# Recurrent attention with experts on eight cores: another order of all engines, weight transfers gated by matmul steps, taps kept with the constants

**Trace summary.** The page is one execution under the profiler, slowest core; times in us unless marked ns, Lnnn a source line. Parts: engine busy times, 40 slices in busy tenths (PEclk is TensorE's granted clock), DMA queues, the critical chain, the costliest instruction groups (busy, mean ns, idle before and its releaser), DMA issues.

```text
span 491.3 us, 23790 instructions; the slowest of 8 cores (479.3 to 491.3 us)
## 1 busy us (share of the span) xinstructions
PE 423.9 (86%) x9877; PEld 310.1 (63%) x9877; DVE 324.9 (66%) x1081; ACT 308.5 (63%) x682; POOL 139.9 (28%) x267
## 2 busy tenths in 40 slices
...
DMA packets 19836, 28.35 MB, mean 58 GB/s; under 512 B 1936, under 2 KB 9360, under 8 KB 19728
## 3 DMA queue, kind: packets, MB, share of 16 engines
...
## 4 chain that ended last, share of the span: by engine, by line
PE 56%; ACT 19%; issue 12%; DVE 10%; DMA 1%; POOL 0%; ACTq 0%; DVEq 0%
PE FB L468 7%; ACT L1287 6%; PE LV L525 6%; PE FB L460 5%; PE CHB L619 4%; PE IA L553 4%; PE IA L575 4%; PE CHB L607 3%; PE FB L651 3%; PE CHB L626 3%; PE ACC L659 3%; PE FB L453 2%; ACT Tf L1395 2%; PE LV L511 2%; DVE KpQ L927 1%
## 5 line engine op out<-in xcount | busy, mean ns | idle before, releaser
L1598 POOL TENSOR_TENSOR kq<-kq,tot 128x256 f32<-128x256 f32 x96 | 63.9, 666 | 170.3 <-PE LV L525 128.6
L1287 ACT ACT_TABLE_LOAD x74 | 94.9, 1283 | 2.0 <-PEq L1733 0.7
L927 DVE TENSOR_TENSOR KpQ<-KpQ,tot 128x320 f32<-128x320 f32 (+1 forms) x96 | 58.6, 611 | 3.2 <-PE LV L525 2.9
L525 PE MATMUL LV<-KpQ,kq 128*32 128x16 f32 (+1 forms) x2560 | 40.6, 193 | 10.7 <-issue 5.2
L1418 ACT ACTIVATE U<-CHB,scal 128x128 f32<-128x128 f32 x64 | 23.3, 365 | 41.0 <-PE CHB L619 40.5
L525 PEld LDWEIGHTS LV<-KpQ,kq 128*32 128x32 f32 x2560 | 31.3, 117 | 24.4 <-issue 15.7
L860 DVE SCALAR_TENSOR_TENSOR act_v<-FB,wpc,act_v 128x511 f32<-128x511 f32 (+2 forms) x48 | 35.3, 736 | 5.8 <-ACT act_v L1331 5.4
L553 PEld LDWEIGHTS IA<-T,Bs 32*32 32x32 f32 x2048 | 24.4, 112 | 23.1 <-issue 16.0
L468 PE MATMUL FB<-xT,wpc 128*128 128x512 f32 x64 | 38.0, 699 | 1.0 <-ACT lz L1295 1.0
L1378 ACT ACTIVATE Ws<-IA 128x64 f32<-128x64 f32 x64 | 14.3, 223 | 38.4 <-PE IA L553 38.0
L651 PE MATMUL FB<-xT,gu 128*128 128x128 f32 x256 | 35.4, 289 | 2.9 <-DVE kq L852 2.3
...
## 6 DMA issues: line engine op xcount, KB each, us to landing
...
```

The lines of the kernel that those rows point to most:

```text
L525: m = mm(packed(small_lv(u)[block_of(b), at:at + n * HT], n, s), k[:, c, b, :], seconds(q[:, c:c + n, b, :], s), start=True, stop=True)
L927: tt(q, q, by.to_broadcast([P, (EXT - lo) // (2 * s), s]), ALU.mult).then_inc(sig(f"queries{l}", u), 1)
L1287: ac.preload_act_table_set(name)
L1598: tt(k, k, by.to_broadcast([P, hi // (2 * s), s]), ALU.mult).then_inc(sig(f"keys{l}", u), 1)
```

**Starting point.**

- median of 3 runs (lowest, highest): 491.8 us (490.2, 498.67)
- the profiled execution's own time: 493.05 us
- its span, slowest of 8 cores (all: 479.3 to 491.3): 491.3 us
- TensorE busy, matmuls: 423.9 us (86%), 9877
- TensorE weight loads busy: 310.1 us (63%)
- VectorE busy: 324.9 us (66%), 1081
- ScalarE busy: 308.5 us (63%), 682
- GpSimd busy: 139.9 us (28%), 267
- chain that ended last: PE 56%, ACT 19%, issue 12%, DVE 10%, DMA 1%
- mean granted TensorE clock, die 0, die 1: 0.901, 0.897
- transfers: 28.35 MB

**Computes.**

```python
# B=2, T=512, HID=256, H=16 heads, D=128, CONV_K=4; 64 experts, INNER=64, TOP_K=8
xn = layernorm(x)
def short_conv(x, w):                      # 4 taps along the tokens, then silu
    y = sum(pad(x)[:, j:j + T, :] * w[None, None, :, j] for j in range(4))
    return silu(y)
q = l2norm(short_conv(xn @ Wq, conv_q_w)) * D ** -0.5
k = l2norm(short_conv(xn @ Wk, conv_k_w))
v = short_conv(xn @ Wv, conv_v_w)
g = -exp(A_log) * softplus(xn @ Wfa @ Wfb + dt_bias)
beta = sigmoid(xn @ Wb)
def step(S, inp):                          # one token, for each head
    S = S * exp(gt)[..., :, None]
    u = (vt - einsum('bhk,bhkv->bhv', kt, S)) * bt[..., None]
    S = S + kt[..., None] * u[..., None, :]
    return S, einsum('bhk,bhkv->bhv', qt, S)
o = scan(step)                             # over 512 tokens
s = (rmsnorm(o, o_norm_w) * sigmoid(xn @ Wga @ Wgb)) @ Wo
W = softmax over the top 8 of (xn @ gate_w.T), 0 elsewhere
inter = silu(gate) * up * W                # gate, up: xn @ gu_w of every expert
ffn = sum over experts (inter @ dp_w) + sigmoid(xn @ sh_gate1_w.T) * shared expert
out = x + s * silu(ffn)
```

**Modification.** All engines get another order of the same steps. In the old order a unit's expert products come soon after that unit's convolutions; in the new one expert 0's come behind unit 3's `turn_k`, and the last ones among the state steps of unit 15. The k projection and the decay of a unit now come ahead of its v projection. The transfers have another order too, and most of them name a TensorE step behind which they begin. The convolution taps move from the last columns of each unit's projection weights into the constants, loaded once; the wait of the second half of the projection weights for the convolutions of two units before falls away. The parts of the new order left out are of the same kind.

```diff
@@ -33,12 +33,13 @@
 EXPERTS, INNER = 64, 64
 PAIRS = EXPERTS // 2
 PPU = PAIRS // HEADS
-WPC = 8 * P + 3 * TAPS
+WPC = 8 * P
 NORM_EPS, LN_EPS = 1e-6, 1e-5
 NEG_BIG = -3.0e38
 TOT_AT = [0] + [sum(EXT >> n for n in range(1, l)) for l in range(1, LEV + 1)]
 NMASK = SMALL_LEV * NC * HT + NC * TILE
-NCONST = P + 4 + 2 * HEADS + 1
+TAP_AT = P + 4 + 2 * HEADS + 1
+NCONST = TAP_AT + HEADS * 3 * TAPS
 DIAG_AT = NX * HT
 WIDE_AT = DIAG_AT + TILE
 OUT_AT = P
@@ -69,7 +70,7 @@
         BI = P + 4
         dt_bias = consts[:, BI:BI + HEADS]
         a_log = consts[:, BI + HEADS:BI + 2 * HEADS]
-        onorm = consts[:, BI + 2 * HEADS:NCONST]
+        onorm = consts[:, BI + 2 * HEADS:TAP_AT]
         mask_sb = sb("mask", P, NMASK)
         mask = mask_sb[:, 0:SMALL_LEV * NC * HT].rearrange("p (l c t) -> p l c t", l=SMALL_LEV, c=NC)
         ident32s = mask_sb[:, SMALL_LEV * NC * HT:NMASK].rearrange("p (c t) -> p c t", c=NC)
@@ -320,8 +321,8 @@
             return wpc[:, u % 2, n * P:(n + 1) * P]
 
         def tap_of(u, n, j):
-            at = 8 * P + n * TAPS + j
-            return wpc[:, u % 2, at:at + 1]
+            at = TAP_AT + (u * 3 + n) * TAPS + j
+            return consts[:, at:at + 1]
 
         def totals(u, l):
 
@@ -368,10 +369,7 @@
                 begin_behind(begin)
                 for step in ("project_z", "project_k1", "project_v1", "project_q"):
                     after(sp, step, u - 2)
-                if h == 1:
-                    for step in ("conv_k3", "conv_v3", "conv_q3"):
-                        after(sp, step, u - 2)
-                cols = slice(0, 4 * P) if h == 0 else slice(4 * P, WPC)
+                cols = slice(h * 4 * P, (h + 1) * 4 * P)
                 sp.dma_start(wpc[:, u % 2, cols], wproj[u * P:(u + 1) * P, cols]).then_inc(d_wp[u % 2], 16)
 
             def load_gate_up(e, a, begin=None):
@@ -412,27 +410,50 @@
                 sp.dma_start(wsd_sb, wsh_down).then_inc(d_pw, 16)
                 sp.dma_start(mask_sb[:, :], masks).then_inc(d_mask, 16)
 
-            load_projections(0, 1); load_prologue(); load_gate_up(0, 1); load_projections(0, 0); load_down(0)
-            load_down(1); load_projections(1, 0); load_gate_up(1, 1); load_projections(1, 1); load_down(2)
-            load_gate_up(0, 0); load_gate_up(2, 1); load_projections(2, 1); route_out(); load_projections(2, 0)
-            load_gate_up(1, 0); spread_routes(0); load_gate_up(3, 1); load_projections(3, 1); load_down(3)
-            load_projections(3, 0); load_gate_up(2, 0); spread_routes(7); load_down(4); load_gate_up(4, 1)
-            spread_routes(1); load_projections(4, 1); spread_routes(4); spread_routes(6); load_projections(4, 0)
-            load_projections(5, 0); load_out(0); spread_routes(3); load_out(1); load_gate_up(3, 0)
-            load_gate_up(5, 1); load_projections(5, 1); spread_routes(5); load_gate_up(4, 0); load_out(2)
-            load_projections(6, 0); load_gate_up(6, 1); load_down(5); load_projections(6, 1); load_projections(7, 0)
...
+            load_projections(0, 1); load_prologue(); load_projections(0, 0); load_out(0); load_projections(1, 0)
+            load_projections(2, 0); load_projections(1, 1); load_projections(2, 1, ("level0", 0))
+            load_out(1, ("project_k0", 1)); load_out(2, ("project_k0", 1)); load_gate_up(0, 0, ("project_z", 2))
+            load_gate_up(0, 1, ("project_v0", 1)); load_down(0, ("project_v1", 1))
+            load_projections(3, 0, ("project_q", 2)); load_projections(3, 1, ("project_q", 2))
+            load_gate_up(1, 0, ("old2", 0)); load_gate_up(1, 1, ("level3", 1)); load_gate_up(2, 0, ("level5", 1))
+            load_gate_up(2, 1, ("project_v1", 2)); load_projections(4, 0, ("inv_t1", 2))
+            load_projections(4, 1, ("inv_t1", 2)); route_out(); load_down(1, ("project_v1", 3))
+            load_projections(5, 0, ("project_k0", 4)); load_projections(5, 1, ("inv_t4", 2))
+            spread_routes(0, ("project_q", 4)); spread_routes(1, ("inv_t6", 2)); load_out(3, ("grow1", 2))
+            load_down(2, ("grow1", 2)); spread_routes(2, ("project_z", 5)); spread_routes(3, ("inv_w3", 3))
...
+            load_gate_up(13, 0, ("inv_t6", 13)); load_gate_up(13, 1, ("turn_v", 14))
+            load_gate_up(14, 0, ("expert_down", 10)); load_down(13, ("project_v1", 15))
+            load_gate_up(14, 1, ("out_project", 12)); load_out(15, ("expert_up", 12))
+            load_gate_up(15, 0, ("inv_w2", 15)); load_gate_up(15, 1, ("expert_gate", 13))
+            load_down(14, ("inv_t4", 15)); load_down(15, ("turn_k", 15))
             sp.wait_ge(end_v, END_OUT)
             sp.dma_start(out, xn[:, 3, :]).then_inc(d_out, 16)
             sp.wait_ge(d_out, 16)
@@ -712,133 +733,132 @@
 
             pe.wait_ge(pro_a, PA_GA)
 
-            project_z(0, fresh=True); project_q(0); project_v(0, 0, ("plus_z", 0)); project_v(0, 1)
-            project_k(0, 0, ("gate_plus", 0)); project_k(0, 1); beta_mm(); route_turn()
-            expert_gate_up(0, 0, ("conv_k3", 0)); expert_gate_up(0, 1); norms(0); level(0, 0)
-            project_q(1, ("expert_hidden", 0), fresh=True); turn_v(0, ("conv_v3", 0)); shared_down(); level(0, 1)
-            inv_w(0, 1); level(0, 2); project_z(1, ("copy_v", 0)); level(0, 3); inv_t(0, 1)
-            project_v(1, 0, ("plus_z", 1)); project_v(1, 1); inv_w(0, 2); level(0, 4); inv_t(0, 2)
...
-            project_q(11, ("copy_k", 9), fresh=True); turn_o(8); inv_w(9, 6); norms(10); inv_t(9, 6); level(10, 1)
-            solve(9, 0); turn_v(10, ("conv_v3", 10)); inv_w(10, 1); grow(9, 0); level(10, 2); inv_t(10, 1)
-            old(9, 1); project_z(11, ("copy_v", 10)); solve(9, 1); project_k(11, 0, ("gate_plus", 11))
-            project_v(11, 0, ("plus_z", 11)); grow(9, 1); inv_w(10, 2); level(10, 3); inv_t(10, 2); old(9, 2)
-            project_v(11, 1); level(10, 4); inv_w(10, 3); solve(9, 2); level(10, 5); grow(9, 2); inv_t(10, 3)
-            project_k(11, 1); old(9, 3); level(10, 6); inv_w(10, 4); solve(9, 3); inv_t(10, 4); read_out(9)
-            out_project(8); turn_k(10, ("conv_k3", 11)); inv_w(10, 5); inv_x(10); inv_t(10, 5)
-            expert_gate_up(10, 0, ("copy_k", 10)); project_z(12, ("conv_v3", 11), fresh=True); expert_gate_up(10, 1)
...
-            inv_t(15, 3); old(14, 3); inv_w(15, 4); solve(14, 3); inv_t(15, 4); read_out(14); level(15, 6)
-            inv_w(15, 5); inv_t(15, 5); inv_x(15); turn_k(15, ("expert_hidden", 15)); inv_w(15, 6); expert_down(14)
-            inv_t(15, 6); solve(15, 0); turn_o(14); grow(15, 0); old(15, 1); solve(15, 1); expert_down(15)
-            grow(15, 1); out_project(14); old(15, 2); solve(15, 2); grow(15, 2); old(15, 3); solve(15, 3)
-            read_out(15); turn_o(15); out_project(15)
+            project_z(0, fresh=True); project_k(0, 0); project_k(0, 1); project_v(0, 0, ("plus_z", 0))
+            project_v(0, 1); beta_mm(); project_q(0, ("conv_k3", 0)); norms(0); route_turn(); level(0, 0)
+            project_z(1, ("conv_v3", 0), fresh=True); level(0, 1); shared_down(); inv_w(0, 1); level(0, 2)
+            project_k(1, 0, ("gate_plus", 0)); inv_t(0, 1); project_k(1, 1); inv_w(0, 2); turn_v(0, ("plus_z", 1))
+            inv_t(0, 2); level(0, 3); project_z(2, ("copy_v", 0), fresh=True); inv_w(0, 3)
+            project_q(1, ("conv_k3", 1)); inv_t(0, 3); level(0, 4); project_v(1, 0, ("plus_z", 2)); inv_w(0, 4)
+            level(0, 5); inv_t(0, 4); project_k(2, 0, ("gate_plus", 1)); project_k(2, 1); level(0, 6); inv_w(0, 5)
...
+            project_k(12, 0, ("gate_plus", 11)); solve(9, 2); level(11, 0); level(10, 4); inv_t(10, 3); grow(9, 2)
+            project_k(12, 1); old(9, 3); project_v(11, 0, ("plus_z", 12)); solve(9, 3); inv_w(10, 4); level(10, 5)
+            read_out(9); inv_t(10, 4); project_v(11, 1); expert_gate_up(7, 0, ("conv_k3", 12)); inv_w(10, 5)
+            level(10, 6); turn_o(9); inv_t(10, 5); inv_x(10); norms(11); expert_gate_up(7, 1); inv_w(10, 6)
+            level(11, 1); out_project(9); inv_t(10, 6); inv_w(11, 1); solve(10, 0); turn_k(10, ("expert_hidden", 7))
+            level(11, 2); inv_t(11, 1); grow(10, 0); project_q(12, ("copy_k", 10)); old(10, 1); level(11, 3)
+            inv_w(11, 2); turn_v(11, ("conv_v3", 11)); expert_down(7); solve(10, 1); level(11, 4); inv_t(11, 2)
+            grow(10, 1); project_z(13, ("copy_v", 11), fresh=True); old(10, 2); inv_w(11, 3); solve(10, 2)
...
+            turn_v(15, ("conv_v3", 15)); solve(14, 2); inv_w(15, 4); level(15, 5); inv_t(15, 4); grow(14, 2)
+            expert_gate_up(13, 1); old(14, 3); level(15, 6); inv_w(15, 5); solve(14, 3); inv_t(15, 5); inv_x(15)
+            read_out(14); inv_w(15, 6); expert_down(12); inv_t(15, 6); turn_k(15, ("expert_hidden", 13))
+            solve(15, 0); expert_down(13); grow(15, 0); turn_o(14); old(15, 1); solve(15, 1)
+            expert_gate_up(14, 0, ("copy_k", 15)); grow(15, 1); expert_gate_up(14, 1); old(15, 2); solve(15, 2)
```

(104 more changed lines are left out.)

614 lines of the change are left out of this document (300 added, 314 removed).

**Predicted.** The prediction took TensorE to bound the kernel nearly everywhere. From 491.8 us it took 5 (tail), 3 (head) and 4 (steady part), giving 480 us, range 466 to 496.

**Outcome.** Change in run time: -6.6%.

| | before | changed |
|---|---|---|
| median of the runs, us | 495.2 (490.2 to 504.2) | 458.9 (455.7 to 460.4) |
| ratio to before, 95% interval | | 0.934 (0.925 to 0.943) |
| the same two timed again, us | 490.3 | 458.1, ratio 0.930 (0.922 to 0.939) |
| profiled span, slowest core | 491.3 | 458.6 |
| TensorE busy / idle in it | 423.9 / 67.4 | 411.5 / 47.1 |

In some executions the cores of one die get a lower clock and the kernel takes some per cent longer; two of the four of the kernel before were such (498.7 and 504.2 us), and the ratios and mean clocks in this document leave such executions out.

The account below looks back on a forecast made before the run.

Parts of the forecast that it names:

- the steady part: Between 60 and 420 us: closer mixing of units' work and fewer table loads take 4 us of 34.9 us TensorE idle time.
- only TensorE's idle time can go: Whole kernel: matrix products stay unchanged, so only TensorE's 67.4 us idle can go, plus what the granted clock gives or takes.
- the chosen starting steps of the transfers give nothing: Weight transfers: their chosen steps lie, by the listing, well ahead of their users, so they bring nothing.
- about 66 table loads for 74, on 6% of the chain: ScalarE in the steady part: 8 loads of 1.283 us fewer, 10 us less; counted within that part's 4 us.
- the taps give nothing: Moved convolution taps drop a transfer wait, but the product using fresh weights first stood idle 0.0 us: nothing.
- the tail gives 5 us: Last 21.3 us: expert products among unit 15's serial state steps fill perhaps half of 10.2 us idle: 5 us.
- the head 3: Before 60 us: the first expert no longer stands before the first level, saving 3 us.
- The rival of the forecast: Each of 16 units stalls TensorE about 1 us more, clock falls 0.01 to 0.02: about 505 us; over 2% slower, chance 0.11.

**Why the prediction was wrong in its size.**

The change made the kernel 6.6 to 7% faster (some 32 us, from 490.3 to 458.1 us where both were timed side by side); 12 us were forecast. The direction was right, and so was the mechanism as far as it went, TensorE's idle time. The main cause is the new order of the engines' steps in the middle of the run: TensorE waits less there, above all inside the inversion, and its clock is higher. Idle time fell by 17.9 us and busy time by 15.5 us in the mean of eight cores. The forecast mis-sized its term for the steady part, 4 us, and had no term for the clock. Point by point:

- *The forecast: only TensorE's idle time can go.* Half right. Idle time fell from 67.4 to 47.1 us on the slowest core of the profiled runs. But busy time fell too, from 423.9 to 411.5 us with the same 9877 matmuls. The mean granted clock rose from 0.908 to 0.946. The prediction named the clock and gave it zero, and in its rival it even had it fall under denser work. This is the first step that failed. The trace of before shows the clock fall in the middle of the work. Here it is in stretches of 5 us; each row has its start and end, its length, TensorE's busy time, and as third number from the end the clock:

```profile
415.00:420.00 5.00, 3.69 (x137) 2.68 (x135) 3.54 (x16) 4.47 (x8) 0.89 (x2) 0.86 0.10 30
420.00:425.00 5.00, 5.00 (x109) 4.64 (x110) 2.40 (x7) 2.60 (x6) 1.54 (x3) 0.50 0.03 7
425.00:430.00 5.00, 5.00 (x28) 2.32 (x30) 1.85 (x7) 1.89 (x4) 0.44 (x1) 0.62 0.00 0
430.00:435.00 5.00, 4.24 (x153) 3.08 (x146) 4.77 (x14) 3.19 (x6) 2.67 (x5) 1.00 0.02 3
```

  A clock of 0.50 is 1.2 of 2.4 GHz, and it came while TensorE was fully busy, behind a stretch with several short gaps (3.69 us busy of 5). The last row shows that gaps don't always do it: TensorE was busy 4.24 us there and about 4.15 us in each of the next two stretches, and the clock stayed at 1.00 for these 15 us. The Trainium skill, in "TensorE: Matmul & The Clock Gate", section "Part 1: The HAM clock gate", states that the half rate is the default and that activity lifts it. These traces agree so far as the changed kernel, in which TensorE is busy 90% of the time and not 86%, had the higher clock. Across the cores and timed runs of the kernel of before, a clock higher by 0.01 goes with a span shorter by about 2.9 us (a fitted line); 0.038 by that is 11 us. This is an estimate, and it is near the 12.4 us of busy time. That fewer waits are what kept the clock up is argued from such rows. It isn't all of it, as the point on the transfers shows.

- *The forecast: the steady part gives 4 us.* The term that was mis-sized is this one. Between 60 us and unit 15's first `solve` the changed kernel was 30.6 us shorter, of which 17.5 us were idle time (40.0 to 22.5). (For 60 to 420 us the forecast read 34.9 us of idle time; it was 34.8.) Of all idle time that went, almost 11 us stood inside the inversion (mean of eight cores). There `inv_w` makes a product W, ScalarE copies it, `inv_t` uses the copy, and the result T is turned by VectorE, or for the largest blocks copied by ScalarE, before the next level; TensorE's waits for the copies of W fell from 7.5 to 2.0 us, those for T from 5.7 to 0.5 us. How much hangs on where TensorE's steps stand shows in a run that moved 25 of the 96 `inv_w` steps of the changed kernel back against their `inv_t` and changed nothing else. It took 491.7 us, ratio 1.003, so nothing of the gain was left. TensorE was idle 11 us more and busy 17.6 us more. This run isn't the old order again: waits for the copies of W were 11.1 us there, 7.5 before and 2.0 in the changed kernel, while those for T stayed at 0.5 us. Spacing alone isn't enough: the old order with 29 such pairs spaced took 495.3 us, ratio 1.009, since the waits moved to the next link (W 7.5 to 2.1 us, T 5.7 to 9.2 us). What the new order has besides is look-ahead. Counted along TensorE's list with each step's usual length (an estimate), a unit's k projection ends 19.5 us of TensorE's work ahead of its level 0 (8.9 before), and 4.7 us lie between two levels (2.5 before). That this look-ahead makes the spacing possible is argued from the orders; it was not tried by itself, and neither was TensorE's order without the new orders of the other engines.

- *The forecast: the chosen starting steps of the transfers give nothing.* Wrong: without them the changed order took 471.9 us, ratio 0.958 against 0.934 and 0.930 with them, so about 12 us. I had asked only whether weights would come in time. The mean granted clock was 0.928 without and 0.946 with them, while TensorE's idle time was 45.7 us without and 43.7 and 42.4 us with them (cores 4 to 7). So most of this isn't waiting, and the clock was lower with nearly the same idle time. What ties the start of a transfer to TensorE's clock stays open.

- *The forecast: about 66 table loads for 74, on 6% of the chain.* The count was right (66), their weight small. With one table for everything, 73 loads fewer, the order of before took 1.85% less (1.1 to 2.6%); 8 loads are by that about 1 us (an estimate). The chain's share said 29 us, and 8 came.

- *The forecast: the taps give nothing.* Alone, in the old order, they made the kernel 0.9% slower (0.4 to 1.4%).

- *The forecast: the tail gives 5 us, the head 3.* Both gave less. From unit 15's first `solve` to the end the kernel took 22.2 us before and takes 20.1 us now, 2.1 us less, with idle time down from 10.2 to 7.9 us. The last experts' products do stand in the state chain's gaps as foretold, in four of its ten gaps. The head gave 0.5 us of idle time: the first expert's wait of 2.3 us is gone, but the norms of unit 0 now wait 3.9 us for their squares and the v projection 3.1 us for its bank.

- *The rival of the forecast: the new order fits a timing that the chip doesn't have.* It didn't come, but the run with 25 `inv_w` moved back shows that it was no idle thought: 25 steps, moved by a few places, cost some 34 us.
